# x tiles 4 to 7 loaded by GpSimd's queue, and their layer-norm work one head pair later

**Trace summary.** The page is one execution under the profiler, slowest core; times in us unless marked ns, Lnnn a source line. Parts: engine busy times, 40 slices in busy tenths (PEclk is TensorE's granted clock), DMA queues, the critical chain, the costliest instruction groups (busy, mean ns, idle before and its releaser), DMA issues.

```text
span 364.6 us, 8505 instructions; the slowest of 8 cores (362.3 to 364.6 us)
## 1 busy us (share of the span) xinstructions
PE 341.3 (94%) x2748; PEld 164.9 (45%) x2792; DVE 245.9 (67%) x436; ACT 192.1 (53%) x373; POOL 199.5 (55%) x151
## 2 busy tenths in 40 slices
PE   4598799998999999999999999999999999999995
PEld 3455544444444444444444444444444444445442
DVE  3977687578544876684496867685396564685886
ACT  1875356445743655489233655479332658444450
POOL 3796159835211786669600786749700565830391
PEclk9999999999999999999999999999999999999999
DMA  6999999999857323316806292313607221324147
GB/s 179 290 199 159 152 145 166 111 177 139 174 67 223 67 55 57 59 30 74 103 17 243 45 182 51 74 31 59 115 2 259 40 50 31 74 43 175 31 98 278
DMA packets 79371, 41.23 MB, mean 113 GB/s; under 512 B 60384, under 2 KB 74976, under 8 KB 79328
## 3 DMA queue, kind: packets, MB, share of 16 engines
q1 hardware_dynamic: 64544, 31.87, 41.0%
q0 software_dynamic: 14640, 8.56, 19.4%
q10 hardware_dynamic: 144, 0.26, 0.2%
HBM read 26.16 MB, written 8.39 MB: 95 GB/s over the span
## 4 chain that ended last, share of the span: by engine, by line
PE 88%; DVE 4%; issue 3%; DMA 2%; POOL 1%; ACT 1%; DVEq 0%; SPq 0%; ACTq 0%; POOLq 0%
PE D L370 21%; PE D L422 15%; PE D L392 15%; PE D L411 15%; PE D L403 14%; DMA x_sb<-x_in 2%; PE D L530 1%; PE PVt L443 1%; PE SS L443 1%; DVE x_sb L832 1%; PE PVt L489 1%; POOL stage L1022 1%; PE PVt L455 1%; PE PVt L502 1%; PE SS L502 1%
## 5 line engine op out<-in xcount | busy, mean ns | idle before, releaser
L1022 POOL TENSOR_SCALAR stage<-x_sb,negm,rstd 128x1024 bf16<-128x1024 f32 x39 | 46.5, 1193 | 76.8 <-ACT rstd L651 75.6
L1027 POOL TENSOR_TENSOR x_sb<-x_sb,bias_sb 128x1024 f32<-128x1024 f32 x32 | 75.3, 2354 | 21.0 <-ACT stage L672 17.3
L1042 POOL TENSOR_TENSOR P<-P,smr 128x512 bf16<-128x512 bf16 x32 | 33.3, 1042 | 51.4 <-DVE smr L921 51.3
L422 PE MATMUL D<-wv,ln2t 128*128 128x512 bf16 x249 | 59.0, 379 | 0.7 <-issue 0.5
L403 PE MATMUL D<-ln2t,wqk 128*128 128x512 bf16 x232 | 56.1, 379 | 1.1 <-ACT kT L743 0.8
L411 PE MATMUL D<-ln2t,wqk 128*128 128x512 bf16 x232 | 55.2, 380 | 1.3 <-issue 1.3
L392 PE MATMUL D<-wo,qT 128*128 128x512 bf16 x248 | 54.8, 379 | 1.3 <-issue 0.8
L636 ACT ACTIVATE junk<-x_sb,negm 128x1024 bf16<-128x1024 f32 x28 | 32.2, 1148 | 20.4 <-DVE negm L813 20.4
L743 ACT CAST kT<-D 128x512 bf16<-128x512 f32 x32 | 18.7, 585 | 41.5 <-PE D L411 40.3
L392 PEld LDWEIGHTS D<-wo,qT 128*128 128x128 bf16 x256 | 24.8, 98 | 29.8 <-issue 0.2
L422 PEld LDWEIGHTS D<-wv,ln2t 128*128 128x128 bf16 x256 | 24.7, 98 | 29.4
(11 more groups left out here) (120 smaller groups left out, 465.4 us busy)
## 6 DMA issues: line engine op xcount, KB each, us to landing
x_sb<-x_in SPq DMA_DIRECT2D x16, 512.0 KB, 8.4
y_out<-x_sb SPq DMA_DIRECT2D x15, 512.0 KB, 3.2
wqk<-w_qk POOLq DMA_DIRECT2D x4, 1024.0 KB, 23.1
wv<-w_v POOLq DMA_DIRECT2D x2, 1024.0 KB, 25.9
wo<-w_out POOLq DMA_DIRECT2D x4, 512.0 KB, 22.3
bias_sb<-bias_in SPq DMA_DIRECT2D x1, 512.0 KB, 8.5
PT<-P SPq DMA_TRANSPOSE x32, 2.5
lnf<-stage SPq DMA_TRANSPOSE x28, 3.1
```

What stands on the lines that cost most here:

```text
L422: mm = te.matmul(bank(d), ln2t[:, i, i4 * 128:i4 * 128 + 128], wv[:, i, half * 512:half * 512 + 512], start=i == 0, stop=i == 7)
L1022: g.tensor_scalar(stage[:, k % 3, :], xs(t), negm[:, m:m + 1], rstd[:, m:m + 1], ADD, MULT).then_inc(s_n[which], 1)
L1027: g.tensor_tensor(xs(t), xs(t), bias_sb[:], ADD).then_inc(s_b1 if which == "n1" else s_b3, 1)
L1042: g.tensor_tensor(p3, p3, smr[:, u % 2].unsqueeze(2).broadcast_to((128, 8, 64)), MULT).then_inc(s_pn, 1)
```

**Starting point.**

| what | before |
|---|---|
| median of 3 runs | 365.9 us (365.51 to 368.72) |
| profiled execution, its own time | 366.12 us |
| its span on the slowest core (core 6) | 364.6 us |
| spans of the 8 cores | 362.3 to 364.6 us, clocks 0.987 to 1.000 |
| busy: PE / DVE / ACT / POOL | 94% / 67% / 53% / 55% |
| share of PE in the chain of waits | 88% |
| first part of block 0, 44 to 97 us: PE busy | 50.9 of 53 us |
| DMA share, slices of 2.75 us from 3 to 96 us | 0.8, then 0.9 or more in each |
| query-key loads 0 to 3: issued, landed | 5.7, 27.8; 20.0, 44.1; 30.5, 50.4; 35.7, 60.5 us |
| value loads 0 and 1: issued, landed | 16.6, 35.9; 36.9, 69.3 us |
| PE's first use of query-key loads 1, 2, 3 and value load 1 | 44.4; 55.4; 66.5; 70.3 us |
| x tile 7: issued, landed | 6.3, 23.1 us |

**Reference program.**

```python
x = x + 0.5 * ffn(layernorm(x))     # complex 512x512 product: out_r = xr Wr^T - xi Wi^T, out_i = xr Wi^T + xi Wr^T
x = x + attn(layernorm(x))          # 16 heads of 64, causal softmax inside chunks of 64 tokens,
                                    # plus sigmoid(q . cum_k / 8) * cum_v * 0.5 from the chunks before
x = x + 0.5 * ffn(layernorm(x))
```

**Change tried.** Tiles 4 to 7 of x are no longer loaded by SyncE at the start but by GpSimd, two before the third normalisation of n2 and two behind it, between query-key loads 2 and 3. The statistics and the first norm of these tiles move from head pairs 0 to 3 and 1 to 4 to head pairs 2 to 5. The special case for block 0 in GpSimd's stream falls away: its `halves` now stand, as in the other blocks, two head pairs behind the norm, which is head pairs 4, 5, 6, 7 for tiles 4, 5, 6, 7, where they stood at 6, 7 and (two of them) behind the last `scale_p`.

```diff
 SIDE = [
-    {1: [("n1", 4)], 2: [("n1", 5)], 3: [("n1", 6)], 4: [("n1", 7)]},
+    {2: [("n1", 4)], 3: [("n1", 5)], 4: [("n1", 6)], 5: [("n1", 7)]},
...
-SIDE_ST = [{0: 4, 1: 5, 2: 6, 3: 7}, {0: 8, 1: 9, 2: 10, 3: 11},
+SIDE_ST = [{2: 4, 3: 5, 4: 6, 5: 7}, {0: 8, 1: 9, 2: 10, 3: 11},
...
+            def load_x(t):
+                g.dma_start(out=xs(t), in_=x_in[t * 128:t * 128 + 128, :]).then_inc(s_xl[t], 16)
...
             load_qk(2)
+            load_x(4)
+            load_x(5)
             shift_scale("n2", 2)
+            load_x(6)
+            load_x(7)
             load_qk(3)
             load_v(1)
...
                 for f in range(8):
                     if f >= 1:
                         scale_p(b, f - 1)

                     if b == 0 and 1 <= f < 5:
                         load_wo(f - 1)
-                    if b == 0 and f >= 6:
-                        halves("n1", f - 2)
-                    if b > 0:
-                        for d in SIDE[b].get(f - 2, []):
-                            halves(*d)
+                    for d in SIDE[b].get(f - 2, []):
+                        halves(*d)
                     for d in SIDE[b].get(f, []):
                         shift_scale(*d)
                         add_bias(*d)
                 scale_p(b, 7)
-                if b == 0:
-                    halves("n1", 6)
-                    halves("n1", 7)
...
-            for t in range(2, 8):
+            for t in range(2, NS):
                 load(t)
```

**Outcome.** Change in run time: +1.3%.

| what | before | after |
|---|---|---|
| median | 365.96 us (4 runs) | 371.99 us (4 runs, 369.69 to 372.06) |
| ratio to the kernel before | | 1.0134 (95% interval 1.0098 to 1.0170) |
| profiled execution, its own time | 366.12 us | 372.06 us |
| its span, slowest core / median of the dies | 364.6 / 363.9 and 364.2 us | 370.5 / 367.6 and 368.4 us |
| start of block 0's out projection, slowest core / median of 8 | 97.2 / 96.5 us | 103.2 / 100.5 us |

Everything happens before the out projection of block 0: it starts 6.05 us later on the slowest core, and the span is 5.9 us longer. The table also shows that the first step is a gain: the third query starts 1.25 us earlier. Then, from 54.2 us on, a head pair takes 6.6 us where it took 5.5.

What follows compares the result with a forecast made beforehand. The prediction took TensorE to bound the kernel where the change acts (busy 50.9 of 53 us), with GpSimd's order costing 5 to 8 us. Sum: 365.9 + 6 = 372 us, range 365.5 to 379 in 8 of 10 cases.

Steps and rivals of the forecast that it cites:

- tile 4's statistics at 54 us: Block 0: x tile 4 was expected around 50 us, before its statistics at 54.
- Full engines: DMA engines are full until 96 us, so the moved 2 MB of x only changes places with weights.
- the loads give nothing back: Start of block 0: TensorE waited for none of the weights, except perhaps query-key load 1 (landed 44.1, used 44.4).
- x tile 4 around 50 us: Moved loads: x tile 4 lands around 50 us, before its statistics at 54.
- Transposes land 14.9 us after issue: Block 0: tile 4's transpose into lnf goes out at 59.6 and lands about 74.5.
- GpSimd stands 6.5 us and then again: GpSimd, block 0: stands from 68 to 74.5 for tile 4's transpose; halves of tiles 5, 6, 7 wait likewise.
- Head pair 4 scaled at 79, pair 5 at 86.5, pair 7 at 97: GpSimd, block 0: scalings come late behind the waiting halves; head pair 4's was at 72.7 before.
- the reciprocal, said to slip for want of a scaling: VectorE's reciprocal at 83.1 needs head pair 5's scaling and slips by about 3.5 us.
- The second half of the attention not before 101 to 104: Block 0: this half, ended at 96.8 before, needs the turned head pair 7, there not before 101 to 104.
- In all 5 to 8 us, later blocks unchanged: Whole kernel: block 0 loses 5 to 8 us, the later blocks nothing.
- The halves' place, the prediction's whole mechanism: GpSimd, block 0: halves right behind the scaling at 66.1 and last output-weight load wait for transposes, delaying the next scaling.
- The chain that the prediction described: Late scaling delays VectorE's reciprocal about 3.5 us; chunk sums behind it delay TensorE's 85.1 product by 2 to 3 us.

**Why the time came out as predicted, and the mechanism did not.**

The forecast was 372 us and slower; 371.99 us was measured (before 365.96, ratio 1.0134, interval 1.0098 to 1.0170). The number is right by luck, from the wrong sum: of its terms most were missed, and the two largest real ones were not in it.

**Main cause: the statistics lost their lead over the norm.** In the kernel before, VectorE took tile t's statistics one head pair ahead of ScalarE's logarithm for its norm. The change moved the statistics by two pairs and the norms by one, so both stand in the same pair. ScalarE runs in order and waits for the statistics (16.0 us in four waits, 0.5 before) ahead of the next pair's query and key copies; scores wait for the key copy, and the head pairs take 6.6 us, not 5.5. That one table entry changed in the kernel before, with nothing else, costs a ratio of 1.0071 (1.0048 to 1.0094), 2.6 us; undone in the changed kernel it brings the whole loss back (0.9983, interval 0.9955 to 1.0010), since the second cause then falls away too. "One head pair later" holds for the norms alone. The prediction itself put tile 4's statistics at 54 us, and never set them beside the logarithm of the same tile's norm. The two slots that tile 4 now takes could be compared in the kernel before, timelines of ScalarE and VectorE:

```profile
51.16 0.30 ACT L644 ACTIVATE lnv<-mv,eps 128x1 f32<-128x1 f32 x1
...
54.54 0.67 DVE L797 BATCH_NORM_STATS2 bn<-x_sb 128x6 f32<-128x512 f32 x1
```

The logarithm in head pair 2 starts 3.4 us before the statistics in head pair 2 do, so a norm moved there with its own statistics has to wait.

**Second cause: a collision between GpSimd and VectorE that needs both moves.** The later pairs and the halves put among the scalings made GpSimd's 2.35 us bias addition of tile 7 run just when VectorE does its scan and copy of the key sums. On cores 4 to 7 the scan took 2.40 to 2.48 us (0.49 before), ending with the addition; on cores 0 to 3 the scan was through and the copy behind it took 2.07 to 2.27 us instead of 0.88. With the halves put back the scan took 0.48 us on all eight cores; with the statistics put ahead it took 0.31 to 1.53 us. With only this addition moved behind the last scaling the ratio fell from 1.0134 to 1.0044. This agrees with the Trainium skill, page "SBUF — State Buffer", section "Who interferes with whom": a VectorE instruction with two SBUF inputs contends with a GpSimd instruction that reads SBUF, a copy or cast can contend too when it runs in a two-port mode, and whichever comes second blocks until the other is done. The scan has two SBUF inputs. The trace agrees, and closely: the scan's row ended 0.17 us after GpSimd's addition in the changed kernel (83.10 and 82.93), and in the kernel before, where it took 0.49 us, also 0.17 us after GpSimd's scaling (78.19 and 78.02). With GpSimd idle the scan took 0.31 us and the copy 0.17 us (core 7 of the changed kernel with the statistics ahead), so the kernel before, with 0.49 and 0.88 us, seems to pay a little for the same overlap.

**A part of that is the clock, on one core.** In the profiled execution the slowest core's gap (TensorE busy for 1.98 of 4 us) was followed by a granted clock of 0.50 for 3 us, which cost 1.9 us against a core without it. The other seven cores spanned 367.2 to 368.7 us, this one 370.5. For the other executions only spans and mean clocks are known: in two of the three one or two cores lie above 370, in the third (369.69 us) none. That these are the same fall of the clock was not shown.

**Point by point.**
- Full engines, so the moved x only changes places with weights; the loads give nothing back: wrong. Query-key load 1 landed at 35.6 us, not 44.1, the third query started 1.25 us earlier, and with the loads alone moved the kernel took 366.03 us, ratio 0.9967 (0.9939 to 0.9995). The prediction saw that load 1 landed 0.3 us ahead of its use, when ScalarE's key copy had just ended, and left open which of the two TensorE had waited for; it was the load. With load 1 there early, the query started at 43.12 us, and that copy only at 43.16. The trace agrees with the Trainium skill, page "DMA: Bandwidth & Descriptors", section "Issuing engines are not separate DMA queues": transfers of all issuers interleave on the same engines, so the early x tiles had been slowing the first weights (load 0 landed in 14.3 us after issue instead of 22.1).
- x tile 4 around 50 us: 44.0.
- Transposes land 14.9 us after issue, GpSimd stands 6.5 us and then again: mis-sized. They landed in 12.6, 14.0, 11.5 and 4.8 us, the first was issued at 57.3 and not 59.6, and GpSimd waited 1.4, 2.2 and 0.2 us.
- Head pair 4 scaled at 79, pair 5 at 86.5, pair 7 at 97: 74.9, 82.9 and 90.1. GpSimd was never the engine that TensorE waited for in the changed kernel; the reciprocal, said to slip for want of a scaling, slipped because of the scan and the long pairs.
- The second half of the attention not before 101 to 104, for want of head pair 7's turned probabilities: it ran at 101.6 to 102.9, without waiting for them.
- In all 5 to 8 us, later blocks unchanged: this held, 6.05 us at the out projection and 5.9 at the end.
- The halves' place, the prediction's whole mechanism, costs little by itself. With the statistics ahead again and the halves as changed, the ratio is 0.9983, though GpSimd waited 5.2 us for a transpose there; with both put back it is 0.9965: some 0.2% (0.7 us), inside the intervals. The chain that the prediction described does run once the long head pairs are gone: with the statistics ahead, the last reciprocal waited 3.56 us for a scaling on the slowest core, and TensorE 1.75 us for the chunk sums behind it (0.71 to 1.75 us over the cores), where 2 to 3 us had been forecast. Most of that is made up before the out projection, which starts 0.7 us later than with both put back (medians 96.0 and 95.3).

**The sum as the runs show it**, in ratios to the kernel before: loads -0.3%; the lost lead +0.7% (1.0039 with only the halves put back against 0.9965 with the statistics put back too; 1.0071 on its own); the halves' order by itself +0.2%; both together a further +0.8% (1.69% between 1.0134 and 0.9965, less 0.74% and 0.18%), which is the collision and the clock behind it. The steps are differences of ratios with intervals of about 0.3% each way, so the smaller ones are sizes, not proofs. How the 0.8% divides between the collision and the clock in unprofiled executions stays open.

**What to carry to other kernels.**

When work is moved in a hand-ordered schedule, list for each moved item its producer and consumer slots before and after: a producer that moves further than its consumer uses up the lead, and on an in-order engine the wait falls on whatever stands behind, here the copies that TensorE lives on. Look for the wait by engine ("ScalarE for the statistics: 16.0 us in four waits") before trusting a story about the engine whose order was rewritten; a predicted time that is hit says nothing for its mechanism. Where short VectorE instructions stand on the critical path, look at what GpSimd runs beside them: here moving one 2.35 us addition off them was worth 0.9%.

**What the runs showed of the hardware that was not expected.**

- VectorE's 128x72 scan took 0.31 us with GpSimd idle, 0.49 us when it met the end of GpSimd's scaling, and 2.40 to 2.48 us when it met the start of a 2.35 us addition; a copy of 128x8 took 0.17 us with GpSimd idle, 0.88 us beside the halves in the kernel before, and 2.07 to 2.27 us behind the start of that addition. On the slowest core the scan ended 0.17 us after GpSimd's row in both kernels, the copies and casts 0.03 to 0.12 us after. VectorE's reductions kept their length (0.69 us) beside the same kind of addition.
- Four 512 KB x loads issued by GpSimd (0.53 to 0.55 us of issue each) landed 1.2 to 2.5 us apart, behind the 1 MB weight load that stood ahead of them (42.1, then 44.0, 45.7, 48.2, 49.4), while in the two kernels 1 MB weight loads with no x load between them landed 6 to 10 us apart.
- One core of eight fell to the lower clock behind a wait of 2.03 us for the last value copy; the other seven waited 1.36 to 1.80 us at the same place and kept the higher one.
